# Fields 8 to 25 of the last two tiles in units of one field, and 30 pairs on GpSimd in place of 40

### Which function is being tuned?

```python
embed = tables[jnp.arange(26)[None, :], sparse_inputs]       # 2048 x 26 x 32
p = jnp.einsum('bfe,bge->bfg', embed, embed)                 # 2048 x 26 x 26
l_z = jnp.einsum('bfe,feh->bh', embed, w_z)                  # 2048 x 256
l_p = jnp.einsum('bfg,fgh->bh', p, w_p)
l_1 = jax.nn.relu(jnp.concatenate([l_z + l_p + l_b, dense_inputs], axis=-1))
h = jax.nn.relu(l_1 @ W1 + b1)                               # 2048 x 128
return jax.nn.sigmoid(h @ Wf + bf)
```

### What was edited?

The unit list of the last phase, which is its stage list too, gets one entry for each of fields 8 to 25. Before it had (8, 12), then pairs of fields up to 22, then single fields. The turn of the rows of fields 20 to 23 moves from before field 22 to before field 23. GpSimd computes 13 pairs of field 24 in place of 18, and 17 pairs of field 25 in place of 22; VectorE computes the others.

```diff
-ENDING = [(0, 4), (4, 8), (8, 12)] + [(f, f + 2) for f in range(12, 22, 2)] + [(f, f + 1) for f in range(22, 26)]
+ENDING = [(0, 4), (4, 8)] + [(f, f + 1) for f in range(8, 26)]
...
-    CHUNK_5_BEFORE = 22
-    POOL_24 = 18
-    POOL_25 = 22
+    CHUNK_5_BEFORE = 23
+    POOL_24 = 13
+    POOL_25 = 17
```

### What does the profiler show before the change?

One profiled execution on the slowest core, in us unless ns is written; L12 is line 12 of the kernel. 1 busy time (PEld: TensorE's weight loads), 2 busy tenths in 40 slices (PEclk: granted clock), 3 DMA queues, 4 the chain that ended last, 5 costly groups with the idle time before them and its releaser, 6 DMA issues.

```text
span 546.1 us, 1770 instructions
## 1 busy us (share of the span) xinstructions
PE 154.1 (28%) x244; PEld 63.2 (12%) x244; DVE 419.9 (77%) x272; ACT 81.2 (15%) x213; POOL 405.7 (74%) x430
## 2 busy tenths in 40 slices
PE   0020202402233026122117005340223633155344
PEld 0000000100011001000002001110001221033222
DVE  4204099899992459999997409899999999939993
ACT  0000000000060011100034001100006310322234
POOL 6777777777777777777777777777777777777791
PEclk9996556555657567656557556855665955566556
DMA  6263435352214434324313443434232342233320
GB/s 152 18 52 24 41 32 46 38 45 21 52 13 51 33 32 52 52 26 40 52 13 25 43 47 34 37 47 52 14 51 14 42 61 35 30 41 45 42 36 4
DMA packets 44571, 21.63 MB, mean 40 GB/s; under 512 B 24448, under 2 KB 42253, under 8 KB 44557
## 3 DMA queue, kind: packets, MB, share of 16 engines
q0 software_dynamic: 13312, 6.84, 24.5%
q1 hardware_dynamic: 31246, 14.67, 10.0%
HBM read 15.14 MB, written 6.30 MB: 39 GB/s over the span
## 4 chain that ended last, share of the span: by engine, by line
POOL 67%; issue 23%; DVE 6%; DMA 1%; PE 1%; ACT 1%; DVEq 0%; POOLq 0%; ACTq 0%
POOL rows L335 67%; DVE prod L401 3%; DVE pairs L415 2%; DMA rows<-in_L_rec_tables,which 1%; PE ps_h L665 1%; ACT pair_rows L559 1%; PE ps_h L693 0%; DMA raw<-in_r_sparse_inputs 0%; DVE rows_T L434 0%; ACT scores L597 0%; PE ps_end L701 0%; ACT hidden L590 0%; DVE pairs_T L446 0%; ACT ps_copy L538 0%; DVE wrap L374 0%
## 5 line engine op out<-in xcount | busy, mean ns | idle before, releaser
L335 POOL DMA_INDIRECT rows<-in_L_rec_tables,which x416 | 393.2, 945 | 128.3 <-issue 125.6
L401 DVE TENSOR_TENSOR prod<-ps_copy,rows 128x256 f32<-128x256 f32 (+34 forms) x130 | 197.5, 1565 | 107.8 <-ACT ps_copy L538 107.6
L415 DVE TENSOR_REDUCE pairs<-prod 128x104 f32<-128x3328 f32 (+24 forms) x58 | 191.4, 3305 | 0.0
L649 PE MATMUL ps_h<-field_rows,wz 128*128 128x512 f32 (+1 forms) x120 | 81.5, 832 | 246.5 <-DMA field_rows<-passage 246.5
L538 ACT COPY ps_copy<-rows 128x256 f32<-128x256 f32 (+3 forms) x52 | 19.6, 376 | 375.4 <-DMA rows<-in_L_rec_tables,which 375.2
L649 PEld LDWEIGHTS ps_h<-field_rows,wz 128*128 128x128 f32 x120 | 32.6, 298 | 294.8 <-DMA field_rows<-passage 241.2
L665 PE MATMUL ps_h<-pair_rows,w_pair 96*128 96x512 f32 (+5 forms) x80 | 43.7, 718 | 52.3 <-ACT pair_rows L559 52.3
L559 ACT COPY pair_rows<-pairs_T 32x384 f32<-32x384 f32 (+2 forms) x84 | 31.2, 372 | 68.4 <-DVE pairs_T L446 67.5
L693 PE MATMUL ps_h<-hidden,w 128*128 128x512 f32 (+1 forms) x20 | 13.6, 827 | 67.5 <-ACT hidden L583 67.5
L665 PEld LDWEIGHTS ps_h<-pair_rows,w_pair 96*128 96x128 f32 (+2 forms) x80 | 21.7, 282 | 76.5 <-ACT pair_rows L559 45.2
L434 DVE STREAM_TRANSPOSE rows_T<-rows 128x512 f32<-128x512 f32 (+2 forms) x35 | 19.6, 561 | 0.0
(11 more groups left out here) (24 smaller groups left out, 23.2 us busy)
## 6 DMA issues: line engine op xcount, KB each, us to landing
rows<-in_L_rec_tables,which POOLq DMA_INDIRECT x416, 3.5
passage<-rows_T SPq DMA_DIRECT2D x72, 64.0 KB, 2.6
field_rows<-passage SPq DMA_DIRECT2D x18, 256.0 KB, 4.0
passage<-rows_T SPq DMA_DIRECT2D x48, 32.0 KB, 2.2
field_rows<-passage SPq DMA_DIRECT2D x12, 128.0 KB, 2.6
wz<-in_L_rec_w_z SPq DMA_DIRECT2D x1, 768.0 KB, 5.6
w_pair<-in_w_low SPq DMA_DIRECT2D x1, 288.0 KB, 5.3
w_back<-in_w_high SPq DMA_DIRECT2D x1, 288.0 KB, 5.6
```

Of the source, the lines that this page charges most:

```text
L335: nc.gpsimd.indirect_dma_start(rows_of(p)[:, f, k, :], None, table_rows, bass.IndirectOffsetOnAxis(ap=which[:, t, f:f + 1], axis=0),).then ...
L401: ins = nc.vector.tensor_tensor(products(p, s)[:, :, at:at + high - low, :], own.broadcast_to([P, tiles, high - low, E]), rows_of(p)[:, lo ...
L415: nc.vector.tensor_reduce(pairs[:, 0:tiles_of(p), first:end], products(p, s), AX.X, ALU.add).then_inc(summed, 1)
L649: ins = nc.tensor.matmul(across(r, ps_h0[:, h, :]), wz[:, j, h * P:(h + 1) * P], side_by_side(r, field_rows[:, j, :, :, :]), start=(j == 0 ...
```

### What were the times without the change?

| what | value |
|---|---|
| median of 3 runs | 547.97 us (547.39 to 548.17) |
| the profiled execution's own time, its span | 547.92 us, 546.1 us |
| VectorE (DVE) busy | 419.9 us, 77% |
| GpSimd (POOL) busy | 405.7 us, 74% |
| ScalarE (ACT) busy | 81.2 us, 15% |
| TensorE (PE) busy | 154.1 us, 28% |
| chain of work that ended last | POOL 67%, issue 23%, DVE 6%, others under 2% |

### Did it help?

Change in run time: -0.57%.

The changed kernel takes 544.72 us (median of 6 runs, 543.56 to 545.04) against 547.79 us for the kernel before in the same comparison. The ratio is 0.9943, with a 95% interval of 0.9932 to 0.9954: 3.1 us faster. The profiled execution took 544.48 us with a span of 542.7 us, 3.4 us less than before.

The account below looks back on a forecast made before the run. VectorE's backlog from near field 17 was taken to set the end: 4.6 us removed, less four reduces at 0.1 and about 0.8 us of waits, net 3.4; then 547.97 - 3.3 = 544.7 us, between 543.6 and 547.0.

Parts of the forecast that it names:

- The bound: Last phase: VectorE's backlog from near field 17 sets the third turn; twelve ScalarE copies (3.04 us) then release TensorE's last products.
- The gain at the third turn: Third turn of pairs in the last phase, before at 533.33: a net 3.4 us earlier.
- the 4.6 us: VectorE by field 17's multiply: 2.2 us of sums, 1.2 of field 16's multiply, about 1.2 of lateness removed.
- What was set against it: VectorE before the third turn: four more reduces at 0.1 us each, about 0.8 us for fields 18, 19 and handshakes.
- The pairs that went back to VectorE: Behind the third turn: ten pairs, about 1.4 us on VectorE, hidden by copies and the first half of TensorE's 3.78 us.
- ready at about 532.8, as VectorE needs it: GpSimd at the end: multiplies shrink from 5.68 to about 4.3 us, so its pairs come in time for VectorE.
- some 0.5 us: Behind the third turn: time to spare after copies and TensorE's first half hide the ten pairs' 1.4 us on VectorE.
- The rival, that handshakes and a ring of four copies eat the head start: Last phase: per-field handshakes use up the gain and the moved 1.4 us ends last: 549.0 us; chance of slower 0.06.

### Why was the prediction right, and where its terms were off?

**The main cause.** In the last phase VectorE sat idle for 7.59 us, with GpSimd gathering at its steady pace (one gather every 1.25 us), because fields 8 to 11 were one unit and counted as landed only with the last of them. Behind that wait VectorE had 41 us of work without a gap up to the third turn (transpose) of pairs, which releases the last layout copies and products; so what shortened the wait moved that turn forward. With single fields from 8 on, VectorE waited 2.5 us in place of 7.6, and the third turn came at 529.14 in place of 533.33. Both halves of the cut are needed. With single fields from 12 on alone the kernel took 548.20 us (547.87 before it), and the wait of 7.2 us stood. With fields 8 to 11 single and units of two from 12 to 21 it took 547.25 us, since VectorE then waited 4.0 us for the second fields of units, 6.0 us in all. In both kernels GpSimd computed 30 pairs, as in the changed one.

**The bound: right.** The forecast said that VectorE's backlog from about field 17 on sets the third turn, and the third turn the end, through twelve copies and the last products. The traces of the kernel before, of the two partial cuts and of the kernel with only GpSimd's share changed keep that order, with 3.0 us for the copies. In the changed kernel itself the chain runs through GpSimd, as told below.

**The gain at the third turn: direction, size and state right, its cause placed too late.** The forecast put field 17's multiply "at about 506, with only field 16's sum owed"; measured were 506.13 and just that (506.94 with the same units and 40 pairs on GpSimd). But it explained the 4.6 us by lateness and unsummed fields at 14 to 17, which finer units there would remove. They don't by themselves: with single fields from 12 on, field 16 was still multiplied at 508.63, against 503.81 in the changed kernel. The lateness at field 16 was the late start at 492, carried along. Finer units from 12 on only keep a head start that finer units from 8 on win.

**What was set against it: too much.** The forecast set 0.8 us for waiting on fields 18 and 19 and for handshakes. From 498.83 to the third turn no wait was left, and with 40 pairs on GpSimd none from 499.65. The forecast also counted four more reduces behind field 17's multiply, at 0.1 us each. There are three (fields 16 to 21 were three units and are now six), and with single fields from 12 on five more cost 0.29 us, 0.06 each. So the third turn moved by 4.2 us in the profiled execution, not by 3.4. That difference is no larger than the spread between executions, though: a second trace with the same single fields has the third turn at 529.95, and one with the units of before at 532.80. By these four the gain is between 2.9 and 4.2 us.

The Trainium skill, in "VectorE: DVE Perf Modes", section on the TRN2 errata, gives an fp32 tensor_tensor add of N elements (N + 151) / 0.96 ns. By it, as an estimate, field 23's multiply (N = 1536) would be 1.76 us; the trace has 1.72, so the formula fits one instruction here. But five cuts priced at its fixed term of 157 ns would be 0.79 us, an estimate too, and nearly three times what was measured here. The measurement decides.

**The pairs that went back to VectorE: hidden, as said.** VectorE finished its own part of fields 24 and 25 at 532.54, 3.40 us behind the third turn, just as the copies ended (532.59). With only the ten pairs moved the kernel took 548.46 us, 0.6 us more than before, but the median span grew by only 0.1 us (546.2 against 546.1). What the other 0.5 us are, outside the span, is open.

**GpSimd "ready at about 532.8, as VectorE needs it": wrong, by 0.75 us of the end.** Its multiplies took 4.40 us as estimated (4.3), but the second one had to wait 0.79 us for field 25 to land, which the sum left out; before, with a longer first multiply, no such wait showed. Its sums came at 533.54, VectorE waited 1.10 us, and TensorE's last pair products took 4.53 us in two pieces where they had taken 3.78 in one. The forecast's slack of "some 0.5 us" was for VectorE's own pairs; GpSimd was given none, and it had become the later of the two. This engine is worth its place in the sum: with the single fields and the old share of 40 pairs it was ready at 535.38, and the kernel took 547.06 us, against 544.72 with 30.

**The rival, that handshakes and a ring of four copies eat the head start: out.** ScalarE's copies take turns in four places (the ring), which now hold four fields only. Single fields added eight copies and eight reduces. ScalarE once waited 2.3 us for a free place in the ring, before its copy at 488.48, but VectorE took up that field at 488.93 without a gap. Ring and handshakes cost no visible wait once VectorE had its backlog.

So 4.2 us were won at the third turn where 3.4 were forecast, and 0.75 us lost to GpSimd where none were: 544.72 us measured against 544.7 forecast. In this trace the two errors cancel, and to that extent the closeness is luck; the forecast's total also took off 3.3 us where its sum gave 3.4. An estimate from the traces shows how the two hang together. In the other trace with single fields the third turn came at 529.95 and the first half of the last pair products at 533.45. Their second half was then due at 535.18 (533.45 + 3.78, less the 2.05 us of that half). In the changed kernel GpSimd let it start at 535.12. So with GpSimd as it is, a third turn 0.8 us later would end the kernel at nearly the same time, and the smaller gain that was forecast there would have been enough.

### What carries over to other kernels?

When an engine is busy without a gap up to the end, look for its last long wait, however far back: that wait is what a finer unit can buy, and cuts behind it buy nothing alone, but keep what the earlier cut wins. Cut both the unit that makes the wait and those behind it. How far back from the end the cuts may stop was not tested; with units of two the last wait was before fields 16 and 17, so single fields from 18 on may not be needed. On where to look, the Trainium skill's "Perfetto Trace Analysis", section "Optimization Strategy", says to find the gaps on the engine that is optimized for and what they wait for, and the gap of 7.59 us was the source of the gain here. Then sum up every engine that feeds the end again, with what each of its instructions waits for, since the gain stops at the next one to be late.

### What did the runs show of the hardware?

Consecutive VectorE instructions overlap in the records: with single fields, field 23's multiply is recorded with 1.72 us from 523.95, and the next instruction starts at 525.59, 1.64 us on. That goes some way to explain why splitting a reduce cost only 0.06 us: the two halves are recorded with 1.27 and 1.34 us where the whole had 2.44, which is 0.17 us more, and an overlap of 0.08 us comes off.

GpSimd's elementwise multiply took nearly twice as long per element as VectorE's: 1.92 us for 832 elements in each partition, where VectorE took 1.01 us (with one operand in PSUM).

When gathered rows land varies between executions: for the same code up to that point, field 14's multiply, which waited for them, began at 498.83 us in one and at 499.65 us in another.
